# One 128-row operand for the experts' inner biases: one matmul per bank in place of two with eight rows

**Trace summary.** One profiled execution on the slowest core, in us unless ns is written; L12 is line 12 of the kernel. 1 busy time (PEld: TensorE's weight loads), 2 busy tenths in 40 slices (PEclk: granted clock), 3 DMA queues, 4 the chain that ended last, 5 costly groups with the idle time before them and its releaser, 6 DMA issues. The chain is left out here.

```text
span 2577.2 us, 33841 instructions
## 1 busy us (share of the span) xinstructions
PE 2220.6 (86%) x13346; PEld 2119.2 (82%) x13346; DVE 1442.5 (56%) x2298; ACT 906.3 (35%) x1229; POOL 606.6 (24%) x284
## 2 busy tenths in 40 slices
PE   4899999999999999999689539587866867999995
PEld 4889999998999999999478539487766855999995
DVE  8433445554654223323678671538874476888885
ACT  1223156665332111111156311114401122677772
POOL 4885500000200534432100225222143001000001
PEclk8899999999999999999789869799987976999997
DMA  3411223333331211110389722010121026999995
GB/s 96 130 25 51 86 92 108 129 108 121 108 107 53 74 37 56 56 37 1 106 269 316 237 74 74 25 53 26 46 90 33 13 75 223 361 347 350 350 338 190
DMA packets 158184, 326.79 MB, mean 127 GB/s; under 512 B 14096, under 2 KB 99296, under 8 KB 158042
## 3 DMA queue, kind: packets, MB, share of 16 engines
q1 hardware_dynamic: 133354, 265.68, 30.2%
q10 hardware_dynamic: 18928, 43.27, 4.7%
q0 software_dynamic: 5760, 15.86, 2.1%
HBM read 278.19 MB, written 46.51 MB: 126 GB/s over the span
## 5 line engine op out<-in xcount | busy, mean ns | idle before, releaser
L580 PE MATMUL banks<-weight_hi,xt_hi 128*128 128x384 f32 (+2 forms) x2208 | 740.8, 336 | 56.7 <-DVE wide_rows L1846 12.7
L583 PE MATMUL banks<-weight_lo,xt_hi 128*128 128x384 f32 (+2 forms) x2208 | 722.8, 327 | 0.0
L584 PE MATMUL banks<-weight_hi,xt_lo 128*128 128x384 f32 (+2 forms) x2208 | 722.3, 327 | 0.0
L580 PEld LDWEIGHTS banks<-weight_hi,xt_hi 128*128 128x128 f32 x2208 | 427.1, 193 | 72.1 <-issue 20.7
L756 POOL TENSOR_TENSOR weight_hi<-weight_raw,zero_col 128x2304 fp32r<-128x2304 f32 (+3 forms) x58 | 198.4, 3421 | 1178.9 <-PE banks L580 590.0
L583 PEld LDWEIGHTS banks<-weight_lo,xt_hi 128*128 128x128 f32 x2208 | 427.1, 193 | 0.6 <-issue 0.6
L584 PEld LDWEIGHTS banks<-weight_hi,xt_lo 128*128 128x128 f32 x2208 | 426.5, 193 | 0.0
L1638 DVE TENSOR_TENSOR weight_lo<-weight_raw,weight_hi 128x2304 fp32r<-128x2304 f32 (+2 forms) x153 | 342.8, 2245 | 88.6 <-ACT weight_hi L1023 88.6
L1023 ACT ACTIVATE weight_hi<-weight_raw 128x2304 fp32r<-128x2304 f32 (+2 forms) x153 | 287.0, 1879 | 71.4 <-PE banks L580 45.9
L758 POOL TENSOR_TENSOR weight_lo<-weight_raw,weight_hi 128x2304 fp32r<-128x2304 f32 (+3 forms) x58 | 254.1, 4381 | 4.6
L2069 PE MATMUL banks<-held_hi,a_rel 128*128 128x384 f32 x550 | 189.1, 344 | 0.3 <-DVE held_lo L1419 0.3
(11 more groups left out here) (370 smaller groups left out, 3898.5 us busy)
## 6 DMA issues: line engine op xcount, KB each, us to landing
weight_raw<-L_ffn_w_in SPq DMA_DIRECT2D x102, 1152.0 KB, 6.4
weight_raw<-L_gnn_W_in SPq DMA_DIRECT2D x32, 1152.0 KB
weight_raw<-L_ffn_W_in SPq DMA_DIRECT2D x17, 1152.0 KB, 7.4
products<-bias_rows SPq DMA_DIRECT2D x80, 192.0 KB, 1.9
slot_in<-slot_rows ACTq DMA_DIRECT2D x34, 384.0 KB, 6.2
slot_out<-bias_rows ACTq DMA_DIRECT2D x34, 384.0 KB, 6.0
weight_raw<-L_ffn_W_in SPq DMA_DIRECT2D x17, 576.0 KB, 6.3
product_back<-products SPq DMA_DIRECT2D x10, 960.0 KB, 4.8
```

What stands on the lines that cost most here:

```text
L580: ins = pe.matmul(dst, s[0], m[0], start=start, stop=False)
L583: pe.matmul(dst, s[0], m[1], start=False, stop=False)
L584: return pe.matmul(dst, s[1], m[0], start=False, stop=stop)
```

**Old kernel.**

| what | value |
|---|---|
| time, median of 3 runs | 2585.4 us (2582.15 to 2585.54) |
| time of the profiled execution | 2578.95 us |
| its span in the profile | 2577.2 us |
| TensorE matmul busy | 2220.6 us (86%), 13346 instructions |
| TensorE weight load busy | 2119.2 us (82%) |
| VectorE busy | 1442.5 us (56%) |
| ScalarE busy | 906.3 us (35%) |
| GpSimd busy | 606.6 us (24%) |
| bias matmuls, line 2172, seen in the trace | 85 with the high, 85 with the low part |
| bias matmuls of the first stage begin | 1294.2 us |
| bias matmuls of the second stage, first to last | 2175.7 to 2515.1 us |

**Task.**

```python
# layer 0: 768 -> 192 -> 384 -> 768
for e in range(NE):
    h = _gelu(x @ W1[e] + b1[e])
    h = _gelu(h @ W2[e] + b2[e])
    y = h @ W3[e] + b3[e]
    out = out + comb[..., e:e + 1] * y
...
# layer 1: 768 -> 1152 -> 768
for e in range(NUM_EXPERTS):
    h = jax.nn.gelu(flat_x @ w1[e] + b1[e], approximate=False)
    y = h @ w2[e] + b2[e]
    out = out + y * gates[:, e:e + 1]
```

**Modification.** The high and the low half of the bias become rows 0 to 7 and 32 to 39 of one operand of 128 rows, and the other rows are zero. The one-hot has a one in both rows of the slot's expert. One matmul per bank then adds both halves. The bias rows are loaded twice, GpSimd clears the operand first, and ScalarE issues these loads after the standard deviation in place of before it.

```diff
--- before.py
+++ after.py
@@ -65,6 +65,7 @@
 HC1 = HID1 // P
 BELOW = -3e38
 SLOT_ROWS = P
+LOW_ROW = 32
 CHOSEN = 2
 MORE = NODES * CHOSEN // (SLOT_ROWS + 1)
 XSLOTS = EXPERTS + MORE
@@ -348,15 +349,17 @@
             place = fe("place", [P, CHOICES], I32)
             is_node = fe("is_node", [P, 1], F32)
             pad_place = fe("pad_place", [P, CHOSEN], F32)
-            past_e = fe("past_e", [EXPERTS, MORE, EXPERTS], F32)
-            slot_expert_f = fe("slot_expert_f", [EXPERTS, XSLOTS], F32)
+            past_e = fe("past_e", [P, MORE, EXPERTS], F32)
+            slot_expert_f = fe("slot_expert_f", [P, XSLOTS], F32)
             slot_expert = fe("slot_expert", [1, XSLOTS], I32)
-            iota_m = fe("iota_m", [EXPERTS, MORE], F32)
-            in_bias = fe2("in_bias", [EXPERTS, HID1])
+            iota_m = fe("iota_m", [P, MORE], F32)
+
+            in_bias = fe("in_bias", [P, HID1], F32R)
             with ExitStack() as first:
-                in_bias_f = allocator(first)[0]("in_bias_f", [EXPERTS, HID1], F32)
-            slot_hot = fe("slot_hot", [EXPERTS, XSLOTS, P], F32R)
-            iota_p = fe("iota_p", [EXPERTS, 1], F32)
+                in_bias_f = allocator(first)[0]("in_bias_f", [P, HID1], F32)
+            slot_hot = fe("slot_hot", [P, XSLOTS, P], F32R)
+            iota_p = fe("iota_p", [P, 1], F32)
+            from_low = fe("from_low", [P, 1], F32)
             scoresT = fe("scoresT", [EXPERTS, COLS], F32)
             combT = scoresT
             gate_raw = fe("gate_raw", [P, KD, EXPERTS], F32)
@@ -490,6 +493,8 @@
         H_AT = [[None, 0, HC0], [None, 0]]
         BIAS_AT = [[0, HID0], [0]]
 
+        BIAS_IN = [16 * 2 * 2 + 2, 16 * 2 * 3 + 4]
+
         def turns(n):
 
             return range(1 - len(LAYERS[n]), XSLOTS)
@@ -807,6 +812,7 @@
             split_rest(U_REL[1], RELS, 2, UNIT)
             def expert_rows(n):
 
+                pool.memset(in_bias_f[:, :], 0.0).then_inc(consts, 1)
                 pool.iota(iota_e[:, :], [[1, EXPERTS]], base=0, channel_multiplier=0, allow_small_or_imprecise_dtypes=True).then_inc(consts, 1)
                 pool.iota(iota_m[:, :], [[1, MORE]], base=0, channel_multiplier=0, allow_small_or_imprecise_dtypes=True).then_inc(consts, 1)
                 pool.memset(ones_e[:, :], 1.0).then_inc(consts, 1)
@@ -817,7 +823,7 @@
                 pool.memset(is_node[:, :], 0.0).then_inc(consts, 1)
                 pool.iota(pad_place[:, :], [[-1, CHOSEN]], base=PAD_FROM + CHOSEN * LAST, channel_multiplier=-CHOSEN,
                           allow_small_or_imprecise_dtypes=True).then_inc(consts, 1)
-                pool.wait_ge(consts, 16 + 9 * (n + 1))
+                pool.wait_ge(consts, 16 + 10 * (n + 1))
 
                 pool.affine_select(out=is_node[:, :], in_=is_node[:, :], compare_op=ALU.is_ge, fill=1.0, base=-LAST,
                                    pattern=[[0, 1]], channel_multiplier=1).then_inc(masks, 1)
@@ -1002,9 +1008,11 @@
                 act.dma_start(gate_raw[:, :, :], chunks(router_w)).then_inc(gate_in, 16)
                 act.dma_start(gate_b[:, :], router_b.rearrange("(e o) -> e o", o=1)).then_inc(gate_in, 16)
                 act.dma_start(out_b[:, :], out_bias).then_inc(gate_in, 16)
+                std_of(LN_FFN[n])
+                act.wait_ge(consts, 16 + 10 * n + 1)
                 for l, src in enumerate(in_biases):
-                    act.dma_start(in_bias_f[:, BIAS_AT[n][l]:BIAS_AT[n][l] + LAYERS[n][l][2]], src).then_inc(gate_in, 16)
-                std_of(LN_FFN[n])
+                    for row in (0, LOW_ROW):
+                        act.dma_start(in_bias_f[row:row + EXPERTS, BIAS_AT[n][l]:BIAS_AT[n][l] + LAYERS[n][l][2]], src).then_inc(in_b_ready, 16)
                 transposes_hi(TR_FFN[n])
                 act.wait_ge(gate_arg, n + 1)
                 act.activation(expo[:, :, :], diff[:, :, :], ACT.Exp).then_inc(gate_exp, 1)
@@ -1486,14 +1494,19 @@
 
                 normalise(LN_FFN[n], X, XE, counted=n == 1)
                 transposes_lo(TR_FFN[n])
-                vec.wait_ge(gate_in, 16 * (5 + 4 * n))
+                vec.wait_ge(gate_in, 16 * 3 * (n + 1))
                 order.step(vec.tensor_copy(gate_w[0][:, :, :], gate_raw[:, :, :]))
                 order.wait()
                 vec.tensor_tensor(gate_w[1][:, :, :], gate_raw[:, :, :], f32(gate_w[0][:, :, :]), ALU.subtract).then_inc(gate_split, 1)
                 biased = sum(width for _, _, width in LAYERS[n][:-1])
-                order.step(vec.tensor_copy(in_bias[0][:, 0:biased], in_bias_f[:, 0:biased]))
-                order.wait()
-                vec.tensor_tensor(in_bias[1][:, 0:biased], in_bias_f[:, 0:biased], f32(in_bias[0][:, 0:biased]), ALU.subtract).then_inc(in_b_ready, 1)
+                vec.wait_ge(in_b_ready, BIAS_IN[n] - 2)
+                order.step(vec.tensor_copy(in_bias[:, 0:biased], in_bias_f[:, 0:biased]))
+                vec.wait_ge(consts, 16 + 10 * (n + 1))
+                order.step(vec.tensor_scalar(from_low[:, :], iota_p[:, :], float(LOW_ROW), -float(LOW_ROW), ALU.is_ge, ALU.mult))
+                order.wait()
+                low = slice(LOW_ROW, LOW_ROW + EXPERTS)
+                vec.tensor_tensor(in_bias[low, 0:biased], in_bias_f[low, 0:biased], f32(in_bias[low, 0:biased]), ALU.subtract).then_inc(in_b_ready, 1)
+                order.step(vec.tensor_tensor(iota_p[:, :], iota_p[:, :], from_low[:, :], ALU.add))
                 every = [P, TILES, EXPERTS]
                 vec.wait_ge(gate_full, 2 * n + 1)
                 vec.tensor_scalar(halves(scoresT[:, :]), ps[0:EXPERTS, 0:2, 0:HALF], gate_b[:, :], None, ALU.add).then_inc(scoresT_ready, 1)
@@ -1514,7 +1527,7 @@
                     order.wait()
                 values = (scores, choice)[n]
 
-                vec.wait_ge(consts, 16 + 9 * (n + 1))
+                vec.wait_ge(consts, 16 + 10 * (n + 1))
                 for k in range(CHOSEN):
                     src = values if k == 0 else others
                     for t in range(TILES):
@@ -1585,14 +1598,14 @@
                 order.wait()
                 vec.tensor_copy(place[:, :], place_f[:, :]).then_inc(placed, 1)
 
-                sg = [EXPERTS, MORE, EXPERTS]
-                order.step(vec.tensor_tensor(past_e[:, :, :], more_end[0:EXPERTS, :].unsqueeze(1).broadcast_to(sg), iota_m[:, :].unsqueeze(2).broadcast_to(sg), ALU.is_le))
-                order.step(vec.tensor_copy(slot_expert_f[:, 0:EXPERTS], iota_e[0:EXPERTS, :]))
+                sg = [P, MORE, EXPERTS]
+                order.step(vec.tensor_tensor(past_e[:, :, :], more_end[:, :].unsqueeze(1).broadcast_to(sg), iota_m[:, :].unsqueeze(2).broadcast_to(sg), ALU.is_le))
+                order.step(vec.tensor_copy(slot_expert_f[:, 0:EXPERTS], iota_e[:, :]))
                 order.wait()
                 order.step(vec.tensor_reduce(slot_expert_f[:, EXPERTS:XSLOTS], past_e[:, :, :], AX.X, ALU.add))
                 order.wait()
                 vec.tensor_scalar(slot_expert[:, :], slot_expert_f[0:1, :], float(EXPERTS - 1), None, ALU.min).then_inc(placed, 1)
-                hots = [EXPERTS, XSLOTS, P]
+                hots = [P, XSLOTS, P]
                 vec.tensor_tensor(slot_hot[:, :, :], slot_expert_f[:, :].unsqueeze(2).broadcast_to(hots),
                                   iota_p[:, :].unsqueeze(2).broadcast_to(hots), ALU.is_equal).then_inc(in_b_ready, 1)
                 weights = share[:, :].unsqueeze(2).broadcast_to(every)
@@ -2167,11 +2180,10 @@
                         for c, (bank, cols, width) in enumerate(banks):
                             if v > 0:
                                 pe.wait_ge(h_act[n], full_of[l, v - 1] - len(banks) + c + 1)
-                            bias = at(in_bias, slice(None), slice(BIAS_AT[n][l] + cols.start, BIAS_AT[n][l] + cols.stop))
-                            for i, part in enumerate(bias):
-                                ins = pe.matmul(ps[:, bank, 0:width], slot_hot[:, v, :], part, start=(i == 0), stop=False)
-                                if c == 0 and i == 0:
-                                    first_after_unit(ins)
+                            bias = in_bias[:, BIAS_AT[n][l] + cols.start:BIAS_AT[n][l] + cols.stop]
+                            ins = pe.matmul(ps[:, bank, 0:width], slot_hot[:, v, :], bias, start=True, stop=False)
+                            if c == 0:
+                                first_after_unit(ins)
                     k_of, rows, _ = LAYERS[n][l]
                     for j in range(parts(n, l)):
                         pe.wait_ge(e_lo[n], RAWS + units + 1)
@@ -2202,7 +2214,7 @@
                     if l < last:
                         full_of[l, v] = fulls
 
-                pe.wait_ge(in_b_ready, 2 * (n + 1))
+                pe.wait_ge(in_b_ready, BIAS_IN[n])
                 transposes_of(0, 0)
                 for turn in turns(n):
                     for l, v in visits(n, turn):
```

**Outcome.** Change in run time: -0.35%.

| | before | after |
|---|---|---|
| time, median of 6 runs each | 2580.97 us | 2573.53 us (2570.04 to 2576.59) |
| ratio, 95% interval | | 0.9965 (0.9949 to 0.9981) |
| profiled execution, its span | 2578.95, 2577.2 us | 2571.97, 2570.2 us |
| period of a slot, first expert stage | 9.1 us | 9.1 us |
| period of a slot, second expert stage | 22.45 us | 22.44 us |

What follows compares the result with a forecast made beforehand. The prediction took TensorE to bound the kernel in both expert stages. It summed 8.9 us (second stage) and 2.5 us (first) to 11.4 us, so 2585.4 - 11.4 = 2574 us, with a range of 2569 to 2580 us.

Steps and rivals of the forecast that it cites:

- in the two expert stages, TensorE bounds the kernel: Both expert stages: TensorE, busy 39.36 of 40 us and 19.32 of 20 us at full clock, sets the time.
- The term of 51 x 0.174 = 8.9 us for the second stage: Second expert stage: removing three 384-column bias matmuls per slot, 51 over 17 slots, saves 0.174 us each, 8.9 us.
- the 0.1 us of it that it had seen to stay: Second stage, last bias matmul to next weight matmul: 0.27 us, 0.1 us beyond the pace, expected to stay.
- The term of 2.5 us for the first stage: First expert stage: removing one 384-column and one 192-column bias matmul per slot saves 17 x 0.15 = 2.5 us.
- its 384-column matmul: First stage: most of this bias matmul's removal lengthens the 0.38 us wait for the transposed hidden rows.
- the 192-column one: First stage: removing this bias matmul is worth 0.11 to 0.20 us per slot.
- Added work: Ahead of each stage: two VectorE operations, a GpSimd clear and doubled bias loads, covered by VectorE's 4.47 us idle.
- The strongest way to a slower kernel: Weight transfers hold the pace, later bias loads delay the gate some 3 us per stage: 2591 us; chance of slower 0.04.

**Why the prediction held in its number and not in its reasons.**

The forecast was 2574 us and the kernel takes 2573.53 us. The direction and the range were right, and the sum behind them was not. That the two times agree to 0.5 us is luck: the forecast took 11.4 us off 2585.4 us, the median of three runs, and the measured gain is 7.4 us, off 2580.97 us, the median of six. In mid-stage, where the 11.4 us were expected, a slot takes as long as before. Some 4.0 us of the gain are located, near the starts and at an end of the expert stages, 2.4 us of them in one period.

- **The step that failed: "in the two expert stages, TensorE bounds the kernel".** It was read from busy shares of 98% and 97%. The period of a slot is closed by another chain. TensorE transposes the hidden rows; ScalarE and VectorE convert weights, and VectorE takes out the low parts of the hidden rows only after two conversions of 2.56 us and the output copies; only then are the banks free for the next slot's transposes. That stretch takes 6.05 us before and 6.02 us after the change, and the bias matmuls lie inside it, beside the chain. In the other 16.4 us of the period TensorE does work without a wait, before and after. Before the change it already waited 0.31 us at the chain's end in every slot, and that small wait was the sign to be read.
- **The term of 51 x 0.174 = 8.9 us for the second stage came out as 0.2 us in mid-stage.** TensorE's work did shrink by more than forecast: 0.80 us per slot from the hidden rows' transposes to the first weight matmul, since 0.27 us of gaps around eight-row operands went as well; the prediction expected the 0.1 us of it that it had seen to stay. All of it became wait: 1.20 in place of 0.31 us per slot, at a period of 22.44 against 22.45 us. Leaving the bias matmuls out entirely gave 2575.9 us with a wait of 1.7 us; issuing them twice gave 2576.55 us with 0.7 us. With the next slot's transposes moved one weight unit later, so that TensorE no longer waits for the banks, the same change was worth 0.93 us per slot; the second stage went from 452.54 to 435.35 us and the kernel from 2576.93 to 2554.96 us. That shows the wait as what took up the forecast gain.
- **The term of 2.5 us for the first stage.** That its 384-column matmul would only lengthen the wait for the hidden rows was right (0.38 to 1.19 us), but the 192-column one went the same way: the period stays 9.1 us. Only two periods near the stage's start, the third and fourth, got shorter, from 6.81 and 8.68 to 6.34 and 8.35 us, 0.8 us together.
- **What gained instead: the starts and ends of the stages.** The second stage is 3.2 us shorter in two pairs of traces: 2.4 us in its second period, 0.7 us at its end, 0.2 us over twelve periods between. In the second period TensorE resumes at 1.2 GHz after a wait. Before the change its clock rose 6.8 us later in both traces, after it 3.6 us later in both. With twice the bias matmuls, but of 128 rows, the clock also rose after 3.6 us, and the period took 15.77 us against 17.69 before and 15.26 after. So this gain goes with the eight-row operand more than with the number of matmuls. That the operand's form delays the rise is likely and not shown: with no bias matmul issued at all, the clock's rise one period earlier, in a stretch without bias matmuls in every kernel, came 5.6 us after TensorE resumed, where the seven other traces had 4.0.
- **What stays open.** 3.2 + 0.8 = 4.0 us are located, the 0.8 us less surely: the first stage as a whole was 0.1 us shorter in one pair of traces and 2.4 us in the other, and two traces of the changed kernel differ there by 1.7 us. The medians differ by 7.4 us, and the two intervals (0.9949 to 0.9981, and 0.9952 to 0.9985 in a rerun) allow from about 4 to 13 us. Of the 7.0 us between the first two profiled spans, 3.4 us lie between the expert stages, where nothing was changed; a second trace of the changed kernel had 630.58 us there, against 630.70 before, so that part is chance. Whether the other 3 us of the medians' difference belong to the change was not settled.
- **Added work.** That it would hide ahead of the stages was right: the gate's scores still wait 4.21 us for TensorE (4.47 us before), and the one-hot takes 2.40 us on VectorE on 128 partitions as on eight.
- **The strongest way to a slower kernel, transfers that hold the pace,** did not come: the second stage's period is closed by the chain above, at a transfer share of 0.94. With the transposes moved they come close: they reach a share of 1.01 at 375 GB/s, and ScalarE waits for weights in that stage, while TensorE is still busy 40.00 of 40 us.

On the form alone, the Trainium skill, "TensorE: Matmul & The Clock Gate", section "Why this matters for your kernels", says that a matmul of few rows takes the time of a full one; the trace agrees for matmuls in a row, 0.17 us for 384 columns with eight rows and with 128.

**What to carry to other kernels.**

A busy share of 98% does not say that an engine sets the period. Look for the wait that recurs once per round, however short, and follow what stands in front of its releaser: here 0.80 us of work per slot, taken out of TensorE beside that chain, only lengthened a wait of 0.31 us. Before a matmul is saved, move the consumer that closes the round; with the same one-word reordering in both kernels the saving was worth 17.2 us in the second stage's traces in place of 3.2, and 22 us between the medians in place of 7. A change whose time comes out as forecast still has to be checked by periods and waits.

**What was not expected of the hardware.**

- With eight-row bias matmuls right after TensorE resumed at 1.2 GHz, it took 6.8 us in two traces and, with the transposes moved, 10.2 us from the resumption to the higher clock, against 3.5 to 3.6 us in four traces with 128-row ones, one of them with the transposes moved. In all of them TensorE worked in that time without a recorded wait. Whether the eight rows are the cause is open, since the rise also moved by 1.6 us between traces where no bias matmul ran in the burst.
- Between operands of eight and of 128 rows there is a gap on TensorE: from the hidden rows' transposes to the first weight matmul six eight-row bias matmuls take 2.32 us and six 128-row ones 2.05 us.
- The same 20 matmuls between the expert stages took 9.60, 9.28 and 8.10 us in different traces, at a mean granted clock of 0.70, 0.72 and 0.83 of full speed. None of these matmuls has an operand of eight rows. In two traces of the same kernel, after the change:

```profile
1639.61 8.10 PE L2249 MATMUL banks<-k_rows,ones_r 128*128 128x384 f32 x20 [9.72 <-DVE k_rows L1726]
```

```profile
1639.02 9.60 PE L2249 MATMUL banks<-k_rows,ones_r 128*128 128x384 f32 x20 [9.71 <-DVE k_rows L1726]
```

The Trainium skill, "TensorE: Matmul & The Clock Gate", section "Part 1: The HAM clock gate (the "warmup" mystery)", says that the point of the rise varies from run to run of one kernel. The two traces agree: the same matmuls differ by 1.5 us.
